# Weight pieces of the third routed expert split beside the shared tiles, two pieces beside each early routed tile

### What does this kernel compute?

```python
x = x + attention_experts(layernorm(x), token_ids, ctx)     # 4 experts, by token id
n = layernorm(x)
shared = silu(n @ sw1.T) * (n @ sw3.T) @ sw2.T
top_p, top_i = top_k(softmax(n @ wr.T), 2)                  # 8 routed experts
gates = top_p / sum(top_p)
x = x + shared + sum over the 2 of gates * ((silu(n @ ew1.T) * (n @ ew3.T)) @ ew2.T)
```

### Which lines change?

The pieces of the third routed expert (9 to 11) are no longer split during the attention tiles: ScalarE makes their high parts between its steps of the first shared tiles, and VectorE, in place of GpSimd, makes their low parts after the last of these tiles. The remaining 15 pieces come beside the routed tiles in the numbers of the list BESIDE, two beside most of the first seven, in place of one beside each. Each expert gets an earliest tile slot (OPENS), so that its pieces precede its tiles in program order; the first tile of an expert is the larger of that slot and the end of the expert before.

```diff
-AHEAD = 4 * UNITS
+AHEAD = 3 * UNITS
...
+OPENS = [RT - min((E - e) * TT, (TOPK * T + (E - e) * (P - 1)) // P) for e in range(E)]
+LEAD = UNITS
+BESIDE = [1, 2, 2, 2, 2, 1, 2, 0, 1, 0, 1, 0, 1]
+BESIDE += [0] * (RT - len(BESIDE))
...
+        def beside(k):
+            n = k - FIRST
+            at = AHEAD + LEAD + sum(BESIDE[:n])
+            return range(at, at + BESIDE[n]) if n < RT else ()
...
             input_high(3)
+            high(AHEAD)
             take_shared(1)
             silu2(3)
             hidden_high(2)
+            high(AHEAD + 1)
             take_shared(2)
             hidden_high(3)
+            high(AHEAD + 2)
             take_shared(3)
             input_high(FIRST)
             input_high(FIRST + 1)
-            high(AHEAD)
             for k in range(FIRST, NK + 2):
                 ffn(k)
-                if AHEAD + k - (FIRST - 1) < NU:
-                    high(AHEAD + k - (FIRST - 1))
+                for n in beside(k):
+                    high(n)
...
-                link(dve.tensor_tensor_scan(base[:, 1:E], ones8[:, 1:E], ntl[:, 0:E - 1], 0.0, ALU.mult, ALU.add))
+                dve.wait_ge(s_const, 9 + E)
+                link(dve.tensor_tensor_scan(base[:, 1:E], ntl[:, 0:E - 1], opens[:, 1:E], 0.0, ALU.add, ALU.max))
...
             hidden_low(3)
+            for n in range(AHEAD, AHEAD + LEAD):
+                low(n)
             input_low(FIRST)
             input_low(FIRST + 1)
             for k in range(FIRST, NK + 2):
...
                 ffn(k)
-                if AHEAD + k - FIRST < NU:
-                    low(AHEAD + k - FIRST)
+                for n in beside(k):
+                    low(n)
```

More of the change, by code:

```diff
@@ L45 @@
 NU = (E + 1) * UNITS
-AHEAD = 4 * UNITS
+AHEAD = 3 * UNITS
 OWN = 4
+OPENS = [RT - min((E - e) * TT, (TOPK * T + (E - e) * (P - 1)) // P) for e in range(E)]
+LEAD = UNITS
+BESIDE = [1, 2, 2, 2, 2, 1, 2, 0, 1, 0, 1, 0, 1]
+BESIDE += [0] * (RT - len(BESIDE))
+assert AHEAD + LEAD + sum(BESIDE) == NU
+assert all(AHEAD + LEAD + sum(BESIDE[:OPENS[e]]) >= (e + 2) * UNITS for e in range(E))
 fp32 = mybir.dt.float32
@@ L111, in build @@
         ones = sb("ones", [P, P], bf16)
-        ones8 = sb("ones8", [P, E])
+        opens = sb("opens", [P, E])
         spare = sb("spare", [P, -(-RT // NY), NY])
@@ L151, in build @@
         base = sb("base", [P, E])
-        fend = sb("fend", [P, E])
         slot_e = sb("slot_e", [P, TT, E])
@@ L188, in build @@
         at_ += E * TT
-        cmpj = aux[:, at_:at_ + RT * E].rearrange("p (r e) -> p r e", r=RT)
+        cmpj = aux[:, at_:at_ + RT * (E - 1)].rearrange("p (r e) -> p r e", r=RT)
         ps = es.enter_context(nc.psum_tensor("ps", [P, 8, 512], fp32))
@@ L352, in _ @@
             pool.memset(minus_half[:, :], -0.5).then_inc(s_const, 1)
-            pool.memset(ones8[:, :], 1.0).then_inc(s_const, 1)
             pool.memset(taken[:, TT, :], 0.0).then_inc(s_const, 1)
@@ L357, in _ @@
             pool.memset(base[:, 0:1], 0.0).then_inc(s_const, 1)
+            for e in range(E):
+                pool.memset(opens[:, e:e + 1], float(OPENS[e])).then_inc(s_const, 1)
             def gather_x(s):
@@ L612, in order_tokens @@
                 dve.wait_ge(s_rank1, 1)
-                dve.wait_ge(s_const, 10)
+                dve.wait_ge(s_const, 9)
                 count = ps_r[:, 0:(TT + 1) * NF].rearrange("p (t e) -> p t e", e=NF)
@@ L856, in tile_experts @@
             def tile_experts():
-                link(dve.tensor_tensor(fend[:, :], base[:, :], ntl[:, :], ALU.add))
-                link(dve.tensor_tensor(cmpj, fend[:, :].unsqueeze(1).to_broadcast([P, RT, E]),
-                                       iota[:, 0:RT].unsqueeze(2).to_broadcast([P, RT, E]), ALU.is_le))
+                link(dve.tensor_tensor(cmpj, base[:, 1:E].unsqueeze(1).to_broadcast([P, RT, E - 1]),
+                                       iota[:, 0:RT].unsqueeze(2).to_broadcast([P, RT, E - 1]), ALU.is_le))
                 link(dve.tensor_reduce(tef[:, :], cmpj, AX, ALU.add))
-                dve.tensor_scalar(te[:, :], tef[:, :], float(E - 1), 1.0, ALU.min, ALU.add).then_inc(s_te, 1)
-                link(dve.tensor_scalar(need[:, :], tef[:, :], float(E - 1), float(AHEAD // UNITS - 2), ALU.min, ALU.max))
+                dve.tensor_scalar(te[:, :], tef[:, :], 1.0, None, ALU.add).then_inc(s_te, 1)
+                link(dve.tensor_scalar(need[:, :], tef[:, :], float(AHEAD // UNITS - 2), None, ALU.max))
                 dve.tensor_scalar(needi[:, :], need[:, :], float(UNITS), OWN - float(UNITS * (AHEAD // UNITS - 2)), ALU.mult,
```

### What did one profiled run look like?

How to read it: one execution, slowest core, us unless ns; L and a number is a source line. 1 busy time by engine, 2 the same in 40 slices (tenths; PEclk the granted TensorE clock), 3 DMA queues, 4 the chain that set the end, 5 groups by cost and what they waited for, 6 DMA issues and landing times.

```text
span 194.5 us, 3901 instructions
## 1 busy us (share of the span) xinstructions
PE 156.3 (80%) x1128; PEld 148.0 (76%) x1128; DVE 117.2 (60%) x328; ACT 92.5 (48%) x214; POOL 105.0 (54%) x148
## 2 busy tenths in 40 slices
PE   4406988579989977599999999999999999996200
PEld 4304977479978876489999999999999999995200
DVE  4856887946875789346656655665443343437830
ACT  3416766468864332356656666565443443422000
POOL 7378879975893017851664665656644123112760
PEclk9999999958999999999999999999999999999755
DMA  4933453363522700315565757661332211128520
GB/s 139 286 100 118 135 123 116 99 174 110 177 72 76 250 5 0 111 54 157 144 188 142 222 150 192 184 178 62 68 94 82 85 56 40 45 68 287 212 98 10
DMA packets 15313, 23.85 MB, mean 123 GB/s; under 512 B 2336, under 2 KB 10912, under 8 KB 15296
## 3 DMA queue, kind: packets, MB, share of 16 engines
q1 hardware_dynamic: 12176, 15.10, 26.5%
q0 software_dynamic: 3120, 8.52, 14.8%
HBM read 18.51 MB, written 5.11 MB: 121 GB/s over the span
## 4 chain that ended last, share of the span: by engine, by line
PE 61%; DVE 12%; DMA 8%; POOL 5%; ACT 5%; issue 5%; SPq 1%; POOLq 1%; DVEq 0%
PE ps L957 49%; PE ps L964 9%; DMA stage<-expert_rows_by_choice 3%; POOL out L443 3%; DMA rows<-in_x,src 2%; DVE stats L661 2%; DMA stage<-in_w 2%; DVE ve L702 2%; DMA expert_rows_by_choice<-h,dst 1%; ACT silu L479 1%; PE ps L1123 1%; DVE aux L838 1%; POOL w_lo L388 1%; PE ps L1010 1%; DVE inT_lo L716 1%
## 5 line engine op out<-in xcount | busy, mean ns | idle before, releaser
L957 PE MATMUL ps<-w_hi,inT_hi 128*128 (+2 forms) x146 | 50.8, 348 | 4.3 <-DVE inT_lo L716 3.0
L957 PE MATMUL ps<-w_hi,inT_lo 128*128 (+2 forms) x146 | 46.9, 321 | 0.0
L957 PE MATMUL ps<-w_lo,inT_hi 128*128 (+2 forms) x146 | 46.9, 321 | 0.0
L957 PE MATMUL ps<-w_hi,hidT_hi 128*128 (+1 forms) x115 | 37.4, 325 | 4.0 <-DVE hidT_lo L746 2.3
L417 POOL DMA_INDIRECT rows<-h_rows,src x23 | 22.2, 967 | 25.1 <-PE ps L964 22.8
L751 DVE TENSOR_TENSOR hid<-silu,ps 128x342 f32<-128x342 f32 x31 | 15.8, 510 | 30.9 <-ACT silu L508 30.9
L957 PEld LDWEIGHTS ps<-w_hi,inT_hi 128*128 128x128 f32 x146 | 28.5, 196 | 7.3 <-issue 4.4
L508 ACT ACTIVATE silu<-ps 128x342 f32<-128x342 f32 x31 | 14.2, 457 | 39.7 <-PE ps L957 37.4
L957 PE MATMUL ps<-w_hi,hidT_lo 128*128 (+1 forms) x115 | 32.9, 286 | 0.0
L957 PE MATMUL ps<-w_lo,hidT_hi 128*128 (+1 forms) x115 | 32.8, 286 | 0.0
L957 PEld LDWEIGHTS ps<-w_lo,inT_hi 128*128 128x128 f32 x146 | 28.8, 197 | 0.0
(11 more groups left out here) (153 smaller groups left out, 274.4 us busy)
## 6 DMA issues: line engine op xcount, KB each, us to landing
stage<-in_w SPq DMA_DIRECT2D x18, 342.0 KB, 3.4
stage<-in_w SPq DMA_DIRECT2D x9, 384.0 KB, 4.2
xa<-in_ctx SPq DMA_DIRECT2D x4, 256.0 KB, 3.8
h_rows<-h SPq DMA_DIRECT2D x8, 128.0 KB, 2.8
rows<-h_rows SPq DMA_DIRECT2D x8, 128.0 KB, 2.2
aux<-expert_rows_by_choice SPq DMA_DIRECT2D x4, 256.0 KB, 6.0
stage<-expert_rows_by_choice SPq DMA_DIRECT2D x4, 256.0 KB, 6.2
rows<-h_rows,src POOLq DMA_INDIRECT x23, 2.9
```

The source lines that it names most:

```text
L957: last = pe.matmul(out, a, b, start=first and q == 0, stop=q == n - 1)
```

### How fast was the old version?

| | |
|---|---|
| time, median of 3 runs | 195.74 us |
| the profiled execution: time, span | 196.35 us, 194.5 us |
| TensorE busy | 156.3 us (80% of the span) |
| VectorE, ScalarE, GpSimd busy | 117.2, 92.5, 105.0 us |
| chain that ended last | TensorE 61%, VectorE 12%, DMA 8%, ScalarE 5%, GpSimd 5% |

### What was expected?

It took TensorE as busy throughout the routed stage and the norm chain as staying in the attention stage. 0.5 us gained and 0.4 us lost summed to no change: likeliest 195.6 us, range 194.2 to 197.6.

### Did it help?

Change in run time: +1.3%.

The changed kernel takes 197.88 us (median of 10 runs, 196.34 to 199.37) against 195.18 us for the kernel before: a ratio of 1.0131, 95% interval 1.0085 to 1.0176. It is slower, by 2.7 us between the medians. The profiled execution took 199.37 us with a span of 197.5 us, the longest of the ten, at a mean granted clock of 0.955; the five shortest, at 0.962 to 0.964, took 196.34 to 197.84 us, so its trace shows more loss than most.

What follows compares the result with a forecast made beforehand.

Steps and rivals of the forecast that it cites:

- a gain of 0.5 us: Attention stage: three weight pieces leave ScalarE, GpSimd and the staging buffers; put at 0.5 us gained, 1.5 at most.
- losses of 0.4 us: 0.2 us from three low splits on VectorE beside the shared tiles, 0.2 us from late hidden tiles in the routed stage.
- it fits, narrowly: Routed stage: a second piece makes VectorE and ScalarE busy about 3.1 and 3.0 us of a 3.5 us tile.
- The prediction's own strongest other way: Routed tiles: landing about 4.5 us, ScalarE holds back silu, four or five tiles stall; 198 us, slower by over 1% 0.16.
- The second mis-sized term: Beside the shared tiles: three VectorE splits of 0.89 us cost 2.7 us, mostly in a wait for TensorE; 0.2 us loss.
- the step with 0.15 us of idle time before it: Attention stage, GpSimd: read as following one of the three splits that go, with GpSimd mostly waiting for VectorE's variance.
- earlier weights had no one to help: Routed stage: TensorE is busy 38.00 of 38.00 us at full clock, so no earlier weight can help it.

### Why was the prediction wrong?

It forecast no change, 195.6 us with a range of 194.2 to 197.6, from a gain of 0.5 us and losses of 0.4 us. The kernel takes 197.88 us against 195.18.

**The main cause is the second piece beside the early routed tiles, with three staging buffers.** With one piece beside each tile, and all else as changed, the kernel took 195.69 us: 2.2 of the 2.7 us were gone. With the third expert split in the attention tiles as before, so that the doubling alone was left, it took 196.74 us, 1.5 us more than the kernel before. A piece's load can start only when the piece three back has been split, and two pieces a tile leave it little time. In the trace of the changed kernel one such load of 342 KB took 5.54 us, ScalarE stood 2.8 us before its high split, and in program order that held back the silu and what follows. TensorE waited 1.2 us for a hidden part and lost more at the next transposes. With a fourth buffer and two pieces a tile the high splits waited 0.0 us and TensorE was busy 22.00 of 22 us, though the DMA engines were as busy as in the changed kernel (a share of 0.72 against 0.70). So that wait came from the tight reuse of buffers and not from the amount of data. That kernel still took 197.45 us; its trace loses time in the attention tiles, so the fourth buffer shows where the wait comes from and is no remedy as it stands.

The doubling is the larger cost in every pair of medians, but not beyond noise: the ratio to the kernel before is 1.0027 (0.9991 to 1.0064) without the doubling and 1.0060 (1.0018 to 1.0102) with two of the low splits moved back, and these intervals overlap.

**The step that failed: "it fits, narrowly".** The prediction set 3.4 us of landing plus 1.7 us of splits, 5.1 us, against 1.5 tiles, 5.25 us, and put the loss at 0.2 us. The landing was a median over the whole kernel, and one at that which it had itself said would not hold, with a DMA share rising towards 0.9 (between 88 and 110 us it rose from 0.62 to 0.70). It was also that of the pieces of 342 KB alone. Every third piece has 384 KB, and as there are three buffers these always fall to the same one:

```profile
stage<-in_w SPq DMA_DIRECT2D x9, 384.0 KB, 4.2
```

With the longest splits of the trace before, 0.86 and 0.95 us, that buffer's turn is an estimated 6.0 us, over 5.25 us before anything slows down (the long wait that was seen was for a piece of 342 KB). A chain with 0.15 us to spare was counted as nearly free: from the first to the eighth routed tile the doubled pieces took 1.2 to 1.4 us more than before in the three traces whose shared tiles were as short as before, and 3.4 us more in the changed kernel's, of which the clock is about 1 us.

The prediction's own strongest other way, landing at about 4.5 us with ScalarE held back in order, is the mechanism that was found, and its chance was set too low. That its 198 us fits is partly luck. It counted the doubled pieces alone, and the doubling alone took 196.74 us, inside the stated range; the rest is the next term. The landing did not grow throughout either (its median is 3.5 us), and the loss was not spread over four or five tiles but sat mostly at one.

**The second mis-sized term: the three low splits ahead of the first routed tile.** They were counted at 2.7 us, mostly inside a wait, with 0.2 us of loss. The wait was there, 2.53 us of idle time of VectorE in the trace before:

```profile
82.28 0.42 DVE L741 TENSOR_TENSOR inT_lo<-ps,inT_hi 128x256 fp32r<-128x256 f32 x1 [2.53 <-ACT inT_hi L502]
```

But the splits took 3.9 us, and the shared tiles grew by 1.2 us, from 24.98 to 26.18. The third split ran beside two adds of GpSimd and took 2373 ns; with only those adds moved it took 951 ns, the shared tiles were back at 24.98 us, and the kernel took 196.14 us. Putting two of the splits behind the input splits gave the same stretch, 25.00 us, and 196.42 us. The price of 0.89 us was a mean over 19 low splits of the kernel before, none of which took over 950 ns; what GpSimd does at the new place was not looked up, though its adds are in the program there and an add of the trace before already took 2.32 us beside VectorE. The Trainium skill, page "SBUF — State Buffer", section "Who interferes with whom", states that a VectorE instruction with two inputs in SBUF contends with a GpSimd instruction that reads SBUF. This trace agrees: the low split has two such inputs, and its excess of 1.42 us is the adds' 1.41 us.

**The clock added about 1 us in one trace.** After TensorE's wait of 2.3 us the granted clock of the changed kernel's profile was at 1.2 GHz from 84 to 87 us, and the first routed tile's up projection took 3.08 us. The kernel with one piece a tile had the same wait and stayed at 2.4 GHz, with 2.08 us for it, and so did the one with four buffers, with 2.12 us. How often it falls there was not settled. By the mean granted clock five of the ten executions, this one among them, are alike (0.953 to 0.955, 197.93 to 199.37 us), but in which stretch theirs fell is not on record, and 14 of 31 executions of the kernel before have a low mean as well (0.950 to 0.958, with a median 1.3 us above that of the others).

The busy times of the changed kernel while the clock was down (the number behind the last bracket is the granted clock):

```profile
84.00:87.00 3.00, 3.00 (x13) 2.94 (x12) 0.27 (x2) 0.65 (x2) 0.45 (x1) 0.50 0.51 170
```

**What was right.** In the attention tiles the splits that left GpSimd and ScalarE were mostly not what others waited for: GpSimd got 1.6 to 2.0 us of idle time before each norm step, and the steps there moved up by 0.3 us. One row was misread on the way: the step with 0.15 us of idle time before it follows a split that stays; the two that follow a split that goes, ahead of the last, had 0.34 and 0.32 us, which leaves the argument as it was. With one piece a tile and two of the low splits behind the input splits the kernel took 195.00 us against 195.20, a ratio of 0.9982 (0.9949 to 1.0014). So the gain under the losses is small, and cannot be told from none. And earlier weights had no one to help: TensorE was already busy without a gap in the routed tiles, with one piece a tile.

### What carries over to other kernels?

Where a ring of buffers is reused, add up the whole loop (release, landing under the load that the change itself makes, and each consumer in its program order) and compare it with the time per turn; do it for the largest piece, and do not count a thin margin as free. Here 0.15 us of 5.25 became a stall, because an engine that waits in order holds back steps that have nothing to do with the buffer. Price an instruction that is moved by what runs beside it in its new place: here two adds of GpSimd took a low split with two inputs in SBUF from 951 to 2373 ns, while gathers that GpSimd issued beside the other two splits left them at 860 to 866 ns. Time freed on an engine that already waits for others was only idle time here.

### What did the runs show of the hardware that was not expected?

A VectorE instruction that is held up does not show as idle: what GpSimd's two adds cost it is inside its own busy time, 2373 ns in place of 951, so the engine looks busy for 3.9 us with 2.5 us of work. Its excess of 1.42 us is the length of both adds, not of one. Moved to a place beside another low split, the two adds took 2.12 us in place of 1.41, and that split 0.97 us. A load of 342 KB, with a median of 3.5 us to landing, took 5.54 us in the tile that mattered. And the same wait of TensorE, 2.26 us, was followed by a granted clock of 0.50 in one trace and of 1.00 in another.
